# GpSimd's queue at the start of the expert stage: batch 1's sixteen scatters in one row, with the adds of tiles 3 to 8 behind them

**Profile.** The page is one execution under the profiler, slowest core; times in us unless marked ns, Lnnn a source line. Parts: engine busy times, 40 slices in busy tenths (PEclk is TensorE's granted clock), DMA queues, the critical chain, the costliest instruction groups (busy, mean ns, idle before and its releaser), DMA issues.

```text
span 928.9 us, 14533 instructions
## 1 busy us (share of the span) xinstructions
PE 690.3 (74%) x4531; PEld 477.3 (51%) x4531; DVE 455.5 (49%) x1005; ACT 363.4 (39%) x920; POOL 331.8 (36%) x324
## 2 busy tenths in 40 slices
PE   0441222274678888987898998899989999979993
PEld 0331111142233343443343542588979999879993
DVE  6435566554675866475878876355611111111120
ACT  0122333365258663536466456512213322213320
POOL 1114455476689862311031114421722111111222
PEclk9866555596599999999999999999999999989997
DMA  6999788699675302797940102597989999899981
GB/s 211 299 277 299 261 299 300 216 326 328 198 223 183 114 3 102 243 332 247 345 158 1 47 1 74 185 328 211 325 280 372 330 329 323 243 337 367 317 251 23
DMA packets 136207, 216.15 MB, mean 233 GB/s; under 512 B 10357, under 2 KB 102058, under 8 KB 135978
## 3 DMA queue, kind: packets, MB, share of 16 engines
q1 hardware_dynamic: 114808, 150.78, 49.1%
q0 software_dynamic: 16784, 61.51, 21.5%
q10 hardware_dynamic: 4546, 3.08, 1.1%
HBM read 160.87 MB, written 56.37 MB: 234 GB/s over the span
## 4 chain that ended last, share of the span: by engine, by line
PE 43%; DMA 26%; DVE 16%; issue 6%; ACT 3%; POOL 3%; SPq 1%; POOLq 1%; DVEq 0%; ACTq 0%
DMA results<-arena,home 10%; PE psum L1528 9%; PE psum L1537 8%; DVE arena L1757 8%; PE psum L1466 7%; PE psum L1292 5%; DMA table<-arena 4%; PE psum L1480 4%; DMA arena<-table,tap_col 3%; DMA arena<-qk_rows 3%; ACT arena L1212 2%; POOL arena L896 2%; PE psum L1426 2%; DMA late_frac<-fracs,frac_index 1%; DMA qk_rows<-arena 1%
## 5 line engine op out<-in xcount | busy, mean ns | idle before, releaser
L1212 ACT ACTIVATE arena<-psum 128x512 f32<-128x512 f32 (+3 forms) x384 | 169.9, 491 | 130.0 <-PE psum L1480 97.5
L1757 DVE TENSOR_REDUCE arena<-psum 128x2 f32<-128x1024 f32 (+2 forms) x192 | 176.2, 954 | 68.5 <-PE psum L1298 53.5
L1262 ACT ACTIVATE arena<-psum,b_cols 128x128 f32<-128x128 f32 x312 | 84.7, 382 | 223.7 <-PE psum L1528 220.4
L1528 PE MATMUL psum<-arena 128*128 128x128 f32 x1248 | 146.1, 275 | 2.8 <-DVE arena L2075 2.6
L1528 PEld LDWEIGHTS psum<-arena 128*128 128x128 f32 x1248 | 144.9, 192 | 5.3 <-issue 3.6
L1537 PE MATMUL psum<-arena 128*128 128x256 f32 x624 | 143.9, 385 | 3.8 <-DVE arena L2093 3.8
L1292 PE MATMUL psum<-arena 96*128 96x512 bf16 (+3 forms) x384 | 108.8, 350 | 33.2 <-DMA arena<-qk_rows 16.7
L1537 PEld LDWEIGHTS psum<-arena 128*128 128x128 f32 x624 | 117.5, 193 | 19.4 <-issue 4.6
L1480 PE MATMUL psum<-arena 99*128 99x512 bf16 (+3 forms) x384 | 111.3, 335 | 15.7 <-ACT arena L1212 10.2
L1292 PEld LDWEIGHTS psum<-arena 96*128 96x128 bf16 x384 | 35.8, 103 | 104.9 <-DVE arena L1757 55.7
L2089 DVE TENSOR_TENSOR arena<-psum,arena 128x256 f32<-128x256 f32 x39 | 16.6, 425 | 144.9 <-PE psum L1537 81.4
(11 more groups left out here) (213 smaller groups left out, 921.2 us busy)
## 6 DMA issues: line engine op xcount, KB each, us to landing
arena<-L_ffn_W SPq DMA_DIRECT2D x78, 1024.0 KB, 7.2
pairs_x<-zeros SPq DMA_DIRECT2D x4, 4160.0 KB, 25.2
arena<-qk_rows SPq DMA_DIRECT2D x16, 768.0 KB, 10.8
table<-arena SPq DMA_DIRECT2D x20, 384.0 KB, 10.1
qk_rows<-arena SPq DMA_DIRECT2D x16, 384.0 KB, 6.2
arena<-pairs_x SPq DMA_DIRECT2D x39, 130.0 KB, 6.4
qk_rows<-arena SPq DMA_DIRECT2D x16, 256.0 KB, 6.3
padded<-arena SPq DMA_DIRECT2D x2, 1328.0 KB
```

The source lines that it names most:

```text
L1212: nc.scalar.activation(probs[at % 2][h][:, q0:512], banks[turn % SCORE_BANKS][:, q0:512], ACT.Exp, scale=DH ** -0.5).then_inc(exp_done, 1)
L1262: ins = nc.scalar.activation(hidden_t[k % SLOTS][:, f], banks[hidden_bank(k) + f // 4][:, (f % 4) * P:(f % 4 + 1) * P], ACT.Relu, bias=b1_ ...
L1528: ins = t_.matmul(banks[first + f // 4][:, (f % 4) * P:(f % 4 + 1) * P], w1_slot[u][:, c, f * P:(f + 1) * P], x_t[:, c], start=c == 0, sto ...
L1757: return v.reduce_max(part[:, 2 * pair:2 * pair + 2, qb], psum[:, first:first + 2, 0:keys], AX_X)
```

**Old kernel.**

| | before |
|---|---|
| time, median of 3 | 930.03 us |
| profiled execution | 930.67 us, span 928.9 us |
| TensorE busy | 690.3 us (74%) |
| VectorE busy | 455.5 us (49%) |
| ScalarE busy | 363.4 us (39%) |
| GpSimd busy | 331.8 us (36%) |
| adds to `results` (L1049) | 23, first at 618.6 us, last at 803.9 us |
| adds to `out` (L1049) | 16 |
| an add, issue to landing | 3.7 / 6.7 / 9.0 us (min / median / max) |
| `results` adds in the chain that ended last | 10% of the span |

**Computes.**

```python
def reference(x, dx, angle, zX, zY, zR, WQ, bQ, WK, bK, WV, bV, WO, bO, Wr, br, W1, b1, W2, b2):
    x = x + attention(rigid_transform(x, dx, angle))      # 16 heads of 16, causal
    y = zX * lap_x(x) + zY * lap_y(x) + zR * x * (1 - x)  # neighbours along features and tokens
    logits = y @ Wr + br                                  # 8 experts, the best 2 of each token
    w = softmax(logits where in top 2, else -inf)
    out = x
    for e in range(8):                                    # 256 -> 1024 -> 256
        out += (relu(y @ W1[e] + b1[e]) @ W2[e] + b2[e]) * w[:, e]
    return out
```

**Modification.** GpSimd still issues the adds of tiles 0 to 2 first. Then it issues all sixteen scatters of batch 1 without an add between them, and the adds of tiles 3 to 8 behind. No other engine's program changes.

```diff
             for t in range(3):
                 add_tile(t)
-            scatter(1, range(SB, SB + 2))
-            add_tile(3)
-            scatter(1, range(SB + 2, SB + 6))
-            add_tile(4)
-            scatter(1, range(SB + 6, 2 * SB))
-            for t in range(5, EARLY_TILES):
+            scatter(1, range(SB, 2 * SB))
+            for t in range(3, EARLY_TILES):
                 add_tile(t)
```

**Outcome.** Run time went up by 0.94%.

The changed kernel takes 936.08 us (median of 6 runs, 933.56 to 943.16) against 928.44 us of the kernel before (6 runs, 919.99 to 931.21). The ratio is 1.0094, with a 95% interval of 1.0059 to 1.0128: about 9 us slower (8.7 us by the ratio; the two medians are 7.6 us apart).

The account below looks back on a forecast made before the run. GpSimd's serial adds to `results` were taken to bound the kernel from 677 to 808 us. Tile 5's add 9 to 10 us later, less 2 to 3 us, made 7 us net: 937.0 us, range 932.5 to 941.5.

Parts of the forecast that it names:

- The bound: From 677 to 808 us GpSimd's serial adds to `results`, steps of 7.45 us, bind; their end releases tile 27's load.
- What the scatters win: Batch 1's row of scatters ends 3.8 us sooner without two adds; tile 9's earlier rows counted as nothing.
- The delay of tile 5's add: Behind the scatters, tile 5's add starts at about 687 us instead of 677.30, 9 to 10 us later.
- The reason for a slow first add: Tile 3's add lands in 8 to 9 us because it is behind the scatters in GpSimd's queue of DMAs.
- What is given back: Slower TensorE and weight loads let adds land sooner by the row's end: 2 to 3 us off the delay.
- one more of the fast adds: While SyncE stands at the copy, adds take 3.77 us; one more of them was to run there.
- the discount: The 2 to 3 us taken off the delay of tile 5's add, leaving 7 us net.
- The catch-up: Adds regain all 10 us before tile 22 and scatters bring tile 9 forward 3.8 us: 927 us; over 0.3% faster, 0.06.
- The clock: TensorE's granted clock should not matter to the time; no size given.

**Why the prediction was right, and which of its steps missed.**

I forecast 937.0 us (932.5 to 941.5), slower by 7 us; 936.08 us was measured. The main cause of the slower time is that two adds to `results`, those of tiles 3 and 4, which ran under batch 1's scatters, now stand behind them. GpSimd's adds of finished tiles to that table in DRAM wait for one another and have a backlog from there to tile 22, so the whole row starts 11.0 us later (tile 5's add 37.6 us after the first scatter instead of 26.6) and ends 10.9 us later; SyncE's copy of `results` to `out`, and the load of tile 27's rows behind it, wait for that end. The timed loss is 0.94%. Two runs carry this. With the same unbroken row of scatters and the two adds left out, the kernel took 928.60 us, a ratio of 0.9981 (0.9946 to 1.0017) to the kernel before. With the old order of scatters and adds, and only tile 5's add held back by 19.5 us, it took 948.75 us, 1.021. So it is not the run of scatters that costs, but the adds' delay. A third run says less: with one pause in the scatters, thirteen of them still in a row, and the adds still behind them it took 943.86 us, 1.0149. The pause won nothing, but tile 5's add started 34.2 us after the first scatter, earlier than in the changed kernel, so the larger loss is not explained by that start.

- *The bound.* I said that the serial adds bound the stage and that their end releases tile 27. The second half held: from the landing of tile 22's add to the end the two kernels took 121.3 and 120.4 us, and in all traces read that far it was 119.4 to 124.1 us, while the landing itself lay between 151.1 and 171.6 us after the first scatter. The first half was too wide: in the kernel before TensorE was busy for all 100 us from 700 to 800, VectorE wrote tiles 9 to 22 in steps of 7.24 us on average (700.63 to 794.80), and the adds of these tiles followed in steps of 7.37. So in that stretch the adds held TensorE up nowhere; what they held up is the copy and the rows of tile 27 behind it.
- *What the scatters win.* Ending the row of scatters 3.8 us sooner was counted as worth nothing. It ended 4.0 us sooner, and with this row kept the kernel without the two adds gained no measurable time.
- *The delay of tile 5's add.* I had 9 to 10 us, from 8 to 9 us for tile 3's add and 7.5 for tile 4's; it was 11.0, since the two steps took 8.1 and 9.2 us.
- *The reason for a slow first add.* I gave the scatters ahead of it in GpSimd's queue of DMAs. The size was right for the changed kernel, 8.1 us; the reason is not settled. The first add behind the scatters took 5.2 us with thirteen of them in a row ahead of it (the run with the pause), 5.7 with fourteen (tile 3's add put back), and 8.1 and 8.2 with sixteen (the changed kernel, and that without the two adds). That is longer behind more scatters; but tile 4's add in the kernel before took 9.3 behind eight in a row, with four more issued behind it.
- *What is given back.* Of the delay I took off 2 to 3 us, since weight loads would slow down with TensorE and the adds land sooner. In the traces of the two kernels the row from tile 5 to tile 22 took 130.4 and 130.3 us: nothing was given back there, though VectorE did wait and TensorE did fall behind, by 7.6 us where it comes to the wait for tile 27. I also counted on one more of the fast adds while SyncE stands at the copy: there were two in either trace (3.71 and 3.77 us; 3.61 and 3.69 in the changed kernel). In the other traces the row took 125.5 to 134.4 us, so it is not fixed. With the delay too low and the discount too high, 7 us was forecast net; the ratio gives 8.7 (0.0094 of 928.44), and the stage in the two traces 10.0. That 937.0 us came within 1 us of the measured time is in part luck: it started from 930.03 us of three runs, where the six runs have 928.44.
- *The catch-up.* I said that the time would come out on the other side if the adds caught up the whole 10 us. A hold that moved tile 5's add by 5.1 us left 0.6 us at tile 22's landing in its trace, with a timed ratio of 1.0017 (0.9974 to 1.0061) and medians 3.8 us apart; one of 19.5 us left 14.7. A small delay nearly vanished in one execution; of the 11 us nothing did in the trace of the changed kernel.
- *The clock.* I said that it should not matter. In the changed kernel TensorE's granted clock was 0.91 in the mean from 700 to 720 us, between its two levels (1.2 and 2.4 GHz), where it was 1.00 (the upper one) in that stretch before; TensorE had stood for 3.03 us at 696 for a buffer, and the 16 matmuls behind that took 5.38 us, where the same group took 3.62 before. The row of adds took its 130 us all the same.

That the adds can't simply be let go together is in the Trainium skill, "DMA: Bandwidth & Descriptors", section "Rules for kernel authors": an accumulating DMA reads its destination and writes it back later, so a write that lands in between is lost, and one waits for the earlier DMA's semaphore. No run here took that wait away. The same page ("Anatomy of one DMA — SWDGE (gpsimd) path") has 2.0 us plus the bytes at 436 GB/s for one DMA issued from GpSimd, which for the 128 KB of an add makes an estimate of 2.3 us. The traces have 3.6 us at the least, with the weight loads standing still at SyncE's wait, and 6.6 in the median; the measurement decides.

What stays open is what sets the step of an add in the row, from 3.6 to 9 us between issue and landing, and so why one execution catches up and another doesn't. A kernel with one of the two adds put back among the scatters was timed at 1.0068 (1.0031 to 1.0106), while in its trace the row ended only 1.1 us late; this half of the change is not settled. Nor does any run separate the two ways by which the delay comes to TensorE, the buffers that VectorE waits for and the rows of tile 27; in both traces the wait for the rows ended last.

**What to carry to other kernels.**

Where one engine issues both free work and links of a serial chain with a backlog, the chain's links go first, as soon as their data is there: the free work fits under a link's flight, but the links can't overlap with each other. Read for it in the timeline: if each link starts when the one before has landed, and the last link gates something, a delay of its start can come out whole at the end (10.9 of 11.0 us here), in large part (14.7 of 19.5) or hardly at all (0.6 of 5.1). And find the point in the traces from which both versions run alike (here the first scatter) and count from there, since the stages ahead can move by more than the effect.

**What the runs showed that I had not expected.**

VectorE's waits for the adds rose from 30.3 us (7 times) to 86.6 us (16 times), and they came through to TensorE. The groups of its timeline in the changed kernel that begin after an idle time behind VectorE, from 699 us on, its last product ahead of the wait for tile 27's rows, and the wait (L2089 is here VectorE's scaling, which follows on the write that waits for the add):

```profile
699.27 5.38 PE L1533 MATMUL psum<-arena 128*128 128x256 f32 x16 [3.03 <-DVE arena L2089]
...
752.87 3.69 PE L1533 MATMUL psum<-arena 128*128 128x256 f32 x16 [0.58 <-DVE arena L2089]
...
760.71 3.69 PE L1533 MATMUL psum<-arena 128*128 128x256 f32 x16 [0.36 <-DVE arena L2089]
...
790.15 3.69 PE L1533 MATMUL psum<-arena 128*128 128x256 f32 x16 [0.22 <-DVE arena L2089]
...
797.84 3.69 PE L1533 MATMUL psum<-arena 128*128 128x256 f32 x16 [0.21 <-DVE arena L2089]
...
808.61 3.73 PE L1524 MATMUL psum<-arena 128*128 128x128 f32 x32
820.75 0.69 PE L1512 MATMUL psum<-cst,arena 128*128 128x128 f32 x2 [8.40 <-DMA arena<-pairs_x]
```

The last two in the kernel before:

```profile
808.14 3.73 PE L1528 MATMUL psum<-arena 128*128 128x128 f32 x32
817.59 0.69 PE L1516 MATMUL psum<-cst,arena 128*128 128x128 f32 x2 [5.71 <-DMA arena<-pairs_x]
```

Between the buffer and TensorE lies another tile's first product, so most of VectorE's waits were covered: TensorE's idle time in the five lines is 4.4 us. With the slower matmuls behind the first of them, TensorE ends its last product before tile 27 168.8 us after the first scatter, 7.6 us later than before (161.1). The longer wait for the rows, 8.40 us instead of 5.71, adds 2.7, and tile 27 starts 10.3 us later. So most of the delay had reached TensorE ahead of the copy; since it then stood waiting for the rows all the same, it is the landing of the row's last add that sets the start of tile 27.

And the row of adds kept its length of 130 us within 0.7 us in four kernels (before, changed, one add put back, two left out), though its start lay between 20.4 and 37.6 us after the first scatter. Eighteen of TensorE's steps of 7.24 us in the kernel before make 130 us as well, so the runs do not show whether the adds themselves set this length, or TensorE with its weight loads.
